# Two adding transfers of one expert in flight, and loops of three pairs of tiles, in the expert stage of a two-layer network

## The diff under test

GpSimd issues the transfer of a tile before it waits for that of the tile before. A table, made by VectorE on one partition, holds for each tile the count of the other buffer's transfers that must have landed first: all earlier ones where the tile belongs to another expert than its predecessor or to none, one fewer where the expert is the same. GpSimd loads the count to a register and waits on it. The loops of TensorE and ScalarE take three pairs of tiles a pass in place of one.

```diff
-                with eng.Fori(0, SLOTS_T // 2 - 2) as t:
-                    turn((0, t + 1), (1, t + 1), (0, t), (1, t))
-                    turn((1, t + 1), (0, t + 2), (1, t), (0, t + 1))
+                with eng.Fori(0, (SLOTS_T // 2 - 2) // PAIRS) as n:
+                    for k in range(PAIRS):
+                        t = n * PAIRS + k
+                        turn((0, t + 1), (1, t + 1), (0, t), (1, t))
+                        turn((1, t + 1), (0, t + 2), (1, t), (0, t + 1))
...
+            PAIRS = 3
...
+                g.iota(turns_before[:, :].rearrange("p (t k) -> p t k", k=2), pattern=[[16, SLOTS_T // 2 + 1], [0, 2]], base=0,
+                       channel_multiplier=0, allow_small_or_imprecise_dtypes=True).then_inc(places_made, 1)
...
+                def add(k, i, fence=None):
+                    pool.wait_ge(ids_ready[k], i + 1)
+                    pool.wait_ge(ye_ready[k], i + 3)
+                    if fence:
+                        pool.wait_ge(ye_out[1 - k], fence(k, i))
+                    pool.sem_inc(waited, 1)
+                    g.indirect_dma_start(out, bass.IndirectOffsetOnAxis(ids[:, k:k + 1], 0), ye[:, k, :], None, compute_op=ALU.add)\
+                        .then_inc(ye_out[k], 16)
+
+                def added(k, i):
+                    pool.wait_ge(ye_out[k], i * 16 + 16)
+                    pool.sem_inc(ye_added[k], 1)
+
+                def rows_apart(k, i):
+                    return pool.value_load(fencei[0:1, bass.ds(i * 2 + k, 1)], min_val=16, max_val=16 * SLOTS_T)
+
+                pool.wait_ge(table_ready, 3)
                 tokens_of(0, 0)
-                with pool.Fori(0, SLOTS_T // 2) as t:
-                    for k in range(2):
-                        pool.wait_ge(ids_ready[k], t + 1)
-                        pool.wait_ge(ye_ready[k], t + 3)
-                        pool.sem_inc(waited, 1)
-                        g.indirect_dma_start(out, bass.IndirectOffsetOnAxis(ids[:, k:k + 1], 0), ye[:, k, :], None, compute_op=ALU.add)\
-                            .then_inc(ye_out[k], 16)
-                        tokens_of(1 - k, t + k)
-                        pool.wait_ge(ye_out[k], t * 16 + 16)
-                        pool.sem_inc(ye_added[k], 1)
+                add(0, 0)
+                tokens_of(1, 0)
+                added(0, 0)
+                add(1, 0)
+                tokens_of(0, 1)
+                with pool.Fori(1, SLOTS_T // 2) as t:
+                    add(0, t, rows_apart)
+                    added(1, t - 1)
+                    tokens_of(1, t)
+                    add(1, t, rows_apart)
+                    added(0, t)
+                    tokens_of(0, t + 1)
+                added(1, LAST)
...
+                link(v.tensor_tensor(group[:, :], eid[:, :], past[:, E - 1, :], ALU.add))
+                link(v.tensor_tensor(fence[:, 1:], group[:, 1:], group[:, 0:SLOTS_T - 1], ALU.is_equal))
+                link(v.scalar_tensor_tensor(fence[:, 1:], group[:, 1:], float(E), fence[:, 1:], ALU.is_lt, ALU.mult))
+                link(v.scalar_tensor_tensor(fence[:, 1:], fence[:, 1:], -16.0, turns_before[:, 2:SLOTS_T + 1], ALU.mult, ALU.add))
+                v.tensor_scalar(fencei[:, 1:], fence[:, 1:], 16.0, None, ALU.max).then_inc(table_ready, 1)
```

More of the change, by code:

```diff
@@ L1303, in experts @@
         eid, eidi = sb("eid", [1, SLOTS_T]), sb("eidi", [1, SLOTS_T], i32)
+        turns_before = sb("turns_before", [1, SLOTS_T + 2])
+        group, fence, fencei = sb("group", [1, SLOTS_T]), sb("fence", [1, SLOTS_T]), sb("fencei", [1, SLOTS_T], i32)
         past = sb("past", [1, E, SLOTS_T])
@@ L1337, in _ @@
                 sp_.wait_ge(pads_in, 16 * E)
-                sp_.wait_ge(table_ready, 2)
+                sp_.wait_ge(table_ready, 3)
                 with sp_.Fori(0, SLOTS_T // 2) as t:
@@ L1408, in _ @@
                 pe.wait_ge(w_loaded, 16 * E * (1 + len(IC)))
-                pe.wait_ge(table_ready, 2)
+                pe.wait_ge(table_ready, 3)
                 expert_turns(pe, gate_up, rows_in, down, hidden)
@@ L1487, in link @@
                     dve.wait_ge(chain, n[0])
-                dve.wait_ge(places_made, 3)
+                dve.wait_ge(places_made, 4)
                 dve.wait_ge(ones_made, 1)
```

## What the kernel has to compute

```python
scores = softmax(x_flat @ gate_w.T)                 # 8 experts
w = scores * in_topk                                # the two best experts of each row
gu = einsum('nh,eih->nei', x_flat, experts_gate_up) # 2 x 352 columns
g, u = gu[..., :I], gu[..., I:]
h = silu(g) * u
expert_out = einsum('nei,ehi->neh', h, experts_down)
out = einsum('neh,ne->nh', expert_out, w)           # + the shared expert, and x
```

## Baseline

| what | value |
|---|---|
| median of 3 runs | 3776.05 us (3775.61 to 3776.88) |
| the profiled execution: own time, span | 3764.44 us, 3762.7 us |
| transfers out<-ye,ids | 136, median 3.8 us from issue to landing |
| 3400 to 3500 us: busy PE, DVE, ACT, POOL | 94.25, 23.84, 33.13, 36.49 us of 100 |
| 3105 to 3115 us: busy PE | 10.00 us of 10 |
| granted TensorE clock in both stretches | 1.00 |

### Profiler output for the unedited kernel

One profiled execution on the slowest core, in us unless ns is written; L12 is line 12 of the kernel. 1 busy time (PEld: TensorE's weight loads), 2 busy tenths in 40 slices (PEclk: granted clock), 3 DMA queues, 4 the chain that ended last, 5 costly groups with the idle time before them and its releaser, 6 DMA issues. The chain is left out here.

```text
span 3762.7 us, 46426 instructions
## 1 busy us (share of the span) xinstructions
PE 2964.0 (79%) x12696; PEld 1908.2 (51%) x12697; DVE 2680.7 (71%) x4101; ACT 2032.6 (54%) x3738; POOL 2645.6 (70%) x2497
## 2 busy tenths in 40 slices
PE   3676868787877878787878696878687759999997
PEld 1444544554554545545454454554545436666665
DVE  2498898989898989898988888888988522222221
ACT  2566656666665657575656666656565313333332
POOL 1389887888888888888887878788899523333333
PEclk8897989889888989898989898989897879999998
DMA  2010111111111110101010101111011053333332
GB/s 67 21 32 28 38 35 36 35 34 37 34 35 34 37 40 31 43 30 41 28 43 32 40 32 37 35 37 36 30 39 37 25 148 55 53 53 53 53 53 44
DMA packets 113257, 155.35 MB, mean 41 GB/s; under 512 B 15601, under 2 KB 72369, under 8 KB 113073
## 3 DMA queue, kind: packets, MB, share of 16 engines
q1 hardware_dynamic: 72624, 99.79, 8.7%
q0 software_dynamic: 26112, 35.81, 5.5%
q10 hardware_dynamic: 14336, 17.57, 1.5%
HBM read 107.36 MB, written 45.76 MB: 41 GB/s over the span
## 5 line engine op out<-in xcount | busy, mean ns | idle before, releaser
L785 POOL TENSOR_TENSOR dbu<-du,bbc 128x512 f32<-128x512 f32 x1024 | 1298.3, 1280 | 129.2 <-DVE h L1269 120.1
L1269 DVE TENSOR_TENSOR_SCAN h<-bank,dbu 128x512 f32<-128x512 f32 x1024 | 1221.6, 1210 | 150.4 <-PE bank L609 67.2
L980 ACT ACTIVATE bank<-delta,amat 128x512 f32<-128x512 f32 x1024 | 704.2, 690 | 532.1 <-DVE h L1269 526.9
L609 PE MATMUL bank<-ident,h 128*128 128x128 f32 x4096 | 643.2, 294 | 403.2 <-DVE acc L1259 378.3
L609 PEld LDWEIGHTS bank<-ident,h 128*128 128x128 f32 x4096 | 512.7, 152 | 704.0 <-DVE acc L1259 366.1
L771 POOL TENSOR_TENSOR acc<-acc,hTc 128x512 f32<-128x512 f32 x480 | 611.2, 1273 | 184.8 <-ACT hTc L964 182.8
L1472 POOL DMA_INDIRECT out<-ye,ids x136 | 213.5, 1570 | 450.3 <-issue 236.1
L964 ACT ACTIVATE hTc<-bank,cT 128x512 f32<-128x512 f32 x480 | 326.9, 681 | 270.8 <-PE bank L609 268.5
L563 PE MATMUL bank<-x4T,w_su 128*128 128x512 f32 (+1 forms) x768 | 430.2, 656 | 0.0
L1519 DVE SCALAR_TENSOR_TENSOR gg<-gt,bank 128x352 f32<-128x352 f32 x136 | 70.9, 521 | 500.3 <-ACT gt L1422 500.3
L1259 DVE SCALAR_TENSOR_TENSOR acc<-bank,cT,acc 128x512 f32<-128x512 f32 x544 | 393.5, 728 | 18.4 <-PE bank L609 16.8
(11 more groups left out here) (197 smaller groups left out, 4522.3 us busy)
## 6 DMA issues: line engine op xcount, KB each, us to landing
bbc<-b_scratch SPq DMA_DIRECT2D x256, 256.0 KB, 3.1
xe<-slots_in SPq DMA_DIRECT2D x136, 129.0 KB
x<-in_x SPq DMA_DIRECT2D x16, 512.0 KB, 3.9
out<-x ACTq DMA_DIRECT2D x16, 512.0 KB, 3.0
w_gu<-in_e_gu ACTq DMA_DIRECT2D x8, 704.0 KB
out<-ye,ids POOLq DMA_INDIRECT x136, 3.8
slots_in<-x,pos POOLq DMA_INDIRECT x128
w_dn<-in_e_dn ACTq DMA_DIRECT2D x16, 128.0 KB
```

The costliest lines, as they stand in the source:

```text
L609: last = tr(scan[f"hT{s}.{t}"][:, m * P:(m + 1) * P], h[:, s % 2, m, t * P:(t + 1) * P], ident[:, :])
L785: g.tensor_tensor(dbu[:, n % 4, :], du[:, m, :], bbc[:, (b * NS + s) % NROW, :], ALU.mult).then_inc(S("dbu_ready"), 1)
L980: f(db(n)[:, :], delta[:, par, m, :], ACT.Exp, scale=amat[:, m, s:s + 1]).then_inc(S("da_ready"), 1)
L1269: v.tensor_tensor_scan(h[:, s % 2, m, :], db(n)[:, :], dbu[:, n % 4, :], 0.0, ALU.mult, ALU.add)\
```

## Measured

The kernel now needs 2.6% less time.

| | before | after |
|---|---|---|
| median of 4 runs | 3775.83 us (3767.35 to 3776.88) | 3677.08 us (3670.87 to 3680.86) |
| ratio, 95% interval | | 0.9742 [0.9722, 0.9762] |
| profiled execution: own time, span | 3764.44 us, 3762.7 us | 3678.60 us, 3676.9 us |

The kernel is 2.6% faster, 98.75 us by the medians. The profiled pair shows less, 85.8 us, mostly because in the execution after the first gate/up product came 9.2 us later (3075.38 us before, 3084.57 us after). Of this, 7.1 us lie ahead of the stage that the change touches: its first memset on GpSimd starts at 3044.60 us, against 3037.50 us before. From the first gate/up product to the end of the span the stage took 687.3 us and now takes 592.3 us, 95.0 us less.

What follows compares the result with a forecast made beforehand. The adding transfers were taken to bound the expert stage before, and TensorE at 4.22 us a tile after. 89 us to the last gate/up product plus 6 us of drain made 95 us: 3681 us, range 3668 to 3706 us.

Steps and rivals of the forecast that it cites:

- The adding transfers bound the stage, and not TensorE: Expert stage: one adding transfer after another sets the pace, each 3.80 to 3.87 us plus GpSimd's steps, 4.94 us a tile.
- The walk takes 0.92 or 1.07 us: GpSimd between transfers: from one landing, counting it and stepping to the next issue takes 0.92 or 1.07 us.
- The permission to issue a transfer while the last is still out takes the walk out of the chain: Inside one expert, issuing before the last transfer lands removes GpSimd's 0.92 or 1.07 us of steps from the chain.
- a tile needs 3.8 us at most: Adding transfers inside one expert: a tile needs at most 3.8 us of transfer, below TensorE's 4.22, so TensorE should limit.
- TensorE's own pace is 4.22 us: Gate/up products at the stage's start: 4.22 us a tile, loop ends included; 132 such steps end 89 us earlier.
- Expert borders cost nothing: At eight expert borders, which still wait for all transfers, the two result buffers should swallow the wait.
- The longer loops give nothing: Longer loop bodies save a few branches, which TensorE's pace does not show.
- The fear that the load of the count and the wait on it add some 0.6 us to every tile, for 3858 us: Opposing case: transfers still finish one by one, 5.5 us a tile over 136 tiles; slower by over 0.2% given 0.03.
- The drain at the end shrinks by 6 us: After the last gate/up product: 21.6 us to the last issue, estimated 6 us less without the backlog of transfers.
- The table is built while the weights come in: Start of the stage: the table of counts is made while weights are still loading; no time was added for it.

## Looking back

### Why the prediction came out as it did

The time was forecast at 3681 us, with a range of 3668 to 3706 us, and came to 3677.08 us. The main cause of the measured 98.75 us is that GpSimd's walk, its steps from a landed transfer to the next issue, no longer stands between the transfers that add each tile's rows to `out`. A tile took 4.93 us before, a transfer of about 3.8 us and a walk of about 1.1 us, and takes 4.22 us now, the time of TensorE's own work. The forecast had this limit, and so the size; it did not have the way there, as it gave to one of two parts what both brought. Point by point:

- *The adding transfers bound the stage, and not TensorE, busy though it was.* Right. A memset of 0.95 us put ahead of each issue made the kernel before 103 us slower (3773.04 to 3876.15 us; 0.46 us a tile by a longer walk, 0.35 us by longer transfers) and left the changed kernel where it was (3679.97 us).
- *The walk takes 0.92 or 1.07 us.* The second number was wrong: the chain of waits of the kernel before gives 1.27 us (3405.17 to 3406.44) at the end of GpSimd's loop and 0.92 us in its middle. The 4.94 us a tile came from the starts and did not depend on it.
- *The permission to issue a transfer while the last is still out takes the walk out of the chain.* This step missed a part: it put the whole gain to the permission. With the counts set so that every tile waits for all earlier transfers, and the rest of the change kept, the kernel took 3732.72 us against 3779.0 us: so 46 us of the gain came with the new order of GpSimd's steps alone (the longer loops were kept too, and give nothing in the changed kernel). Before, the release of the buffer, the end of the loop and the waits of the next tile came behind the landing; in the new order only the preparation of the issue does, and the walk is 0.79 us. The issues came 0.29 us closer, 39 us over 135 steps. The permission on top of it gives the other half: the ratio to the kernel before goes from 0.9881 to 0.9742, 1.4% or some 52 us.
- *The next transfer may go out while the last is still out, so that a tile needs 3.8 us at most.* True of the program, but the transfers hardly overlap, as issues lie 4.2 us apart: their data lie at least 1.7 us apart in time, and only 14 of 135 issues went out before the last packet of the transfer ahead. What overlaps is the last 0.78 us of steps with the tail of a transfer: one landed at 3647.54 us and the next was issued 0.12 us later. With the wait for all earlier transfers a tile took 4.65 us, only 0.43 us above TensorE's pace, and that is all there was to win beyond the reordering.
- *TensorE's own pace is 4.22 us.* Right, and it was the step that fixed the size: 132 tiles took 556.6 us, 4.217 us each and together 89.3 us less than before, where the forecast had 89 us, at a granted clock of 1.00, the upper of the two levels (2.4 GHz). It was read from the first tiles of the kernel before, while the two result buffers still let TensorE run ahead.
- *Expert borders cost nothing.* Right. At one border the issues came 4.94 us (3302.04 to 3306.98) and then 3.44 us apart, while the gate/up products around it started at 3304.20, 3308.41 and 3312.63, in step.
- *The longer loops give nothing.* Right: with one pair of tiles a pass and the rest of the change kept, the kernel took 3678.28 us.
- *The fear that the load of the count and the wait on it add some 0.6 us to every tile, for 3858 us.* This did not come about. Even with the wait for all earlier transfers the walk was 0.79 us, as the load stands ahead of the wait for the landing.
- *The drain at the end shrinks by 6 us.* It shrank by 4.9 us (21.6 to 16.7 us from the last gate/up product to the last issue); the empty tiles at the end still wait for each other, 4.6 to 5.2 us each.
- *The table is built while the weights come in.* Right: the last step of the table on VectorE ended at 3053.6 us and TensorE began at 3083.3 us, after the last weights. Whether the change lengthens the start a little is open: from the stage's first memset to its first product it took 37.9 to 39.3 us in three profiles without the table and 40.0 to 41.1 us in five with it.

The borders have to wait at all because two experts may add to the same row. The Trainium skill, "DMA: Bandwidth & Descriptors", section "Two DMAs through the same engine are not ordered", says that a transfer may read bytes before an earlier one on the same queue has written them, and that only the completion semaphore gives an order; no run here left a border open, so none shows it. The Trainium skill, "Perfetto Trace Analysis", section "DMA Instruction — SWDGE (GPSIMD)", says that the recorded end of a transfer issued by GpSimd is the moment when its last descriptor is made, and not when the data have moved. The traces agree: in the kernel before, the row of the issue lasts 1.57 us, and the landing follows 3.8 us after its start.

### What to carry to other kernels

Where a chain alternates between a transfer and an engine's steps to the next one, look first at which steps stand behind the wait only by their place in the program; moving them so that they no longer stand between landing and issue was worth 46 of the 98.75 us here, without any second transfer in flight. To size such a change, look for a stretch of the same trace in which the buffers were not yet full: it shows the pace of the next limit directly, and how far there is to go. A probe that lengthens a suspected step must be longer than the gap it could hide in.

### What the hardware showed that was not expected

A memset of 0.52 us on GpSimd put ahead of each issue of the kernel before cost no time (3778.43 us against 3779.0 us): it fits into a piece of 0.53 to 0.55 us ahead of the issue in which the engine was idle anyway. One of 0.95 us lengthened the walk by 0.46 us. With that longer memset the adding transfers of the kernel before took 4.3 us to land at the median instead of 3.8 us. Those whose data began to move at most 0.5 us ahead of the load of a later tile's rows took 4.43 us on average, the others 3.97 us; no run tried whether the loads are the cause.
